# The opening of a fused feed-forward, attention, feed-forward kernel in another order

**Profile.** One profiled execution on the slowest core, in us unless ns is written; L12 is line 12 of the kernel. 1 busy time (PEld: TensorE's weight loads), 2 busy tenths in 40 slices (PEclk: granted clock), 3 DMA queues, 4 the chain that ended last, 5 costly groups with the idle time before them and its releaser, 6 DMA issues.

```text
span 776.6 us, 17535 instructions
## 1 busy us (share of the span) xinstructions
PE 730.9 (94%) x6846; PEld 250.7 (32%) x6846; DVE 694.6 (89%) x880; ACT 637.2 (82%) x1196; POOL 259.5 (33%) x525
## 2 busy tenths in 40 slices
PE   3998858999999999999999999999999999999994
PEld 1576311222222222222222222222222222224473
DVE  4768757999999999999999999999999999996383
ACT  2443744799999999999999999999999999999842
POOL 3433001255545455233323233323222222424221
PEclk9889955799999999999999999999999999999998
DMA  6000000000011011011000000000000000000000
GB/s 216 1 1 0 1 0 2 1 4 4 25 23 25 25 25 26 24 25 39 3 4 4 4 4 3 5 19 5 4 3 5 5 6 20 7 7 3 6 28 28
DMA packets 22674, 12.45 MB, mean 16 GB/s; under 512 B 13088, under 2 KB 21152, under 8 KB 22336
## 3 DMA queue, kind: packets, MB, share of 16 engines
q1 hardware_dynamic: 11328, 8.77, 4.0%
q0 software_dynamic: 9056, 2.04, 1.6%
q10 hardware_dynamic: 2208, 0.53, 0.3%
HBM read 7.34 MB, written 2.33 MB: 12 GB/s over the span
## 4 chain that ended last, share of the span: by engine, by line
DVE 65%; PE 24%; issue 4%; ACT 2%; DMA 1%; ACTq 1%; DVEq 1%; POOL 0%; POOLq 0%
DVE mh L812 59%; PE ps L1326 7%; PE ps L1313 4%; PE ps L1294 3%; PE ps L1214 2%; PE ps L1114 2%; PE ps L1190 2%; DMA biasB<-in_L_attn_bo_dram 1%; DVE ring L674 1%; PE ps L1173 1%; DVE xn L606 1%; ACT KT L1019 1%; DVE top L820 1%; PE ps L1180 1%; PE ps L1343 1%
## 5 line engine op out<-in xcount | busy, mean ns | idle before, releaser
L812 DVE TENSOR_REDUCE mh<-ps 128x2 f32<-128x1024 f32 x512 | 584.8, 1214 | 5.9 <-PE ps L1294 5.8
L1070 ACT ACTIVATE ring<-ps 128x512 f32<-128x512 f32 x1024 | 551.0, 600 | 33.6 <-PE ps L1313 15.0
L1326 PE MATMUL ps<-ring,Vx 128*32 128x256 f32 x4096 | 325.0, 392 | 0.9 <-ACT outT L1078 0.9
L1294 PE MATMUL ps<-KT,QT 48*128 48x512 bf16 x1024 | 210.0, 394 | 10.2 <-DVE mh L812 10.0
L1313 PE MATMUL ps<-QT,KT 51*128 51x512 bf16 x1024 | 212.4, 388 | 1.1
L1326 PEld LDWEIGHTS ps<-ring,Vx 128*32 128x32 f32 x4096 | 82.1, 108 | 156.9 <-ACT ring L1070 142.4
L1313 PEld LDWEIGHTS ps<-QT,KT 51*128 51x128 bf16 x1024 | 51.8, 92 | 219.2 <-ACT ring L1070 204.7
L542 POOL DMA_DIRECT2D rope<-outT x80 | 43.1, 544 | 179.9 <-ACT outT L1078 171.1
L531 POOL DMA_DIRECT2D QT<-mrow x128 | 72.0, 568 | 42.0 <-DVE mrow L829 38.5
L1294 PEld LDWEIGHTS ps<-KT,QT 48*128 48x128 bf16 x1024 | 50.0, 94 | 67.8 <-DVE mh L812 30.3
L519 POOL TENSOR_TENSOR mp<-zeros,top 128x8 bf16<-128x8 f32 x32 | 6.4, 200 | 193.7 <-DVE top L820 193.7
(11 more groups left out here) (132 smaller groups left out, 361.2 us busy)
## 6 DMA issues: line engine op xcount, KB each, us to landing
rope<-rope_tables SPq DMA_DIRECT2D x2, 1024.0 KB, 10.9
QT<-mrow SPq DMA_DIRECT2D x128, 0.8 KB
QT<-mrow POOLq DMA_DIRECT2D x128, 0.8 KB, 1.7
rope<-outT SPq DMA_DIRECT2D x80, 8.0 KB
rope<-outT POOLq DMA_DIRECT2D x80, 8.0 KB, 1.7
q_bounce<-XB SPq DMA_DIRECT2D x3, 384.0 KB, 2.4
QT<-q_bounce SPq DMA_DIRECT2D x18, 64.0 KB
QT<-q_bounce POOLq DMA_DIRECT2D x18, 64.0 KB, 3.2
```

The costliest lines, as they stand in the source:

```text
L812: v.tensor_reduce(mh[:, n // A_STEP % 2, :, q, kb], ps[:, bank:bank + 2, :], AX.X, ALU.max)\
L1070: a.activation(ring[:, n % PRING, :], ps[:, exp_bank(n), :], ACT.Exp, scale=SCALE).then_inc(p_ready, 1)
L1294: mm = t.matmul(ps[:, A0 + 2 * (n % 2) + h, :], QT[rows, j, at:at + P], KT[rows, j, kb * CS:(kb + 1) * CS], start=True, stop=True)
L1326: mm = t.matmul(ps[r:r + 32, PO, 0:QH], Vx[:, kt, col:col + 32], ring[:, (2 * n + h) % PRING, half * QH:(half + 1) * QH], start=(kt == 0), ...
```

**Starting point.**

- time, median of 3 runs: 779.21 us (777.72 to 780.5)
- span of the profiled execution: 776.6 us
- busy: TensorE, VectorE, ScalarE, GpSimd: 94%, 89%, 82%, 33% of the span
- chain that ended last: VectorE 65%, TensorE 24%, issue 4%, ScalarE 2%
- of it, the maxima of the attention (L812, VectorE): 59%

**Task.**

```python
def _absmean_core(W):
    gamma = jnp.mean(jnp.abs(W)) + EPS
    Ws = W / gamma
    Wq = jnp.sign(Ws) * jnp.minimum(jnp.round(jnp.abs(Ws)), 1.0)
    return (Wq, gamma)
...
def _L0_ffn_ref(x, W_fc, ln_w, ln_b, W_proj):
    h = jnp.einsum('btd,hd->bth', x, absmean(W_fc))          # 128 -> 512
    h = jax.nn.gelu(h, approximate=False)
    h = layernorm(h, ln_w, ln_b)
    return jnp.einsum('bth,dh->btd', h, absmean(W_proj))     # 512 -> 128
...
def _L0_attn_ref(x, wq, bq, wk, bk, wv, bv, wo, bo):         # 16 heads of 8
    q, k, v = (proj(w, bias) for w, bias in ((wq, bq), (wk, bk), (wv, bv)))
    q = q * cos + rotate_half(q) * sin
    k = k * cos + rotate_half(k) * sin
    scores = jnp.einsum('bhqd,bhkd->bhqk', q, k) / np.sqrt(HD)
    attn = jax.nn.softmax(scores, axis=-1)
    out = jnp.einsum('bhqk,bhkd->bhqd', attn, v).transpose(0, 2, 1, 3).reshape(b, s, HID)
    return out @ wo.T + bo

x = x + 0.5 * _L0_ffn_ref(_layernorm(x), W_fc, ln_w, ln_b, W_proj)
x = x + _L0_attn_ref(_layernorm(x), wq, bq, wk, bk, wv, bv, wo, bo)
x = x + 0.5 * _L0_ffn_ref(_layernorm(x), W_fc, ln_w, ln_b, W_proj)
```

**Modification.** ScalarE's wait for the small loads and its set-up copies stand in a function `set_up`, called after `take_xt(0)` instead of before it. The two rope tables are loaded when x and the small weights are in. `ln_w` gets a semaphore of its own. The warming matmuls are 7 instead of 10 and stand before the first weight transposes. Chunk 0 is normalised before the turned weights are copied, and the expand waits for that copy by a semaphore of its own. Only the ones columns of Vx are set, right after the scale of chunk 0 instead of after the first residual. The folding stands before chunk 1 is normalised, and some transposes and statistics change places with their neighbours.

```diff
--- before.py
+++ after.py
@@ -62,8 +62,8 @@
 LATE = {(NG - 2, 19): ("O", 0), (NG - 2, 23): ("O", 1), (NG - 2, 31): ("O", 2),
         (NG - 1, 11): ("F", 0), (NG - 1, 15): ("F", 1), (NG - 1, 23): ("F", 2)}
 
-WARM = 10
-W_DMAS = 10
+WARM = 7
+W_DMAS = 9
 
 QK_SEQ = ("K0", "Q0", "K1", "K2", "K3")
 UNIT_SEQ = ("K0", "Q0", "K1", "Q1", "K2", "Q2", "K3", "Q3")
@@ -201,6 +201,7 @@
         x0_in = sem("x0_in")
         x_in = sem("x_in")
         w_in = sem("w_in")
+        fold_w_in = sem("fold_w_in")
         wf_in = sem("wf_in")
         wp_in = sem("wp_in")
         rope_in = sem("rope_in")
@@ -213,6 +214,7 @@
         below_ready = sem("below_ready")
         tern_ready = sem("tern_ready")
         tern_turned = sem("tern_turned")
+        wfc_ready = sem("wfc_ready")
         act_setup = sem("act_setup")
         fold_in = sem("fold_in")
         folded = sem("folded")
@@ -337,6 +339,8 @@
             sp.dma_start(X[:, 0:CT, :], tokens[:, 0:CT, :]).then_inc(x0_in, 16)
             sp.dma_start(wpj_n[:, :], w_proj).then_inc(wp_in, 16)
             sp.dma_start(X[:, CT:NT, :], tokens[:, CT:NT, :]).then_inc(x_in, 16)
+            sp.wait_ge(x_in, 16)
+            sp.wait_ge(w_in, 16 * W_DMAS)
             for n in range(2):
                 sp.dma_start(rope[:, n, :], rope_dram[:, n, :]).then_inc(rope_in, 16)
 
@@ -451,11 +455,13 @@
                 pool.wait_ge(h_var, c + p * NC + 1)
                 g.tensor_tensor(rsh[:, :], var4[:, :], half_neg[:, :], ALU.pow).then_inc(h_rs, 1)
 
-            for c in range(NC):
+            ln_scale(0, 0, 0)
+            g.memset(Vx[:, :, 0:NH * VW].rearrange("p t (h n) -> p t h n", n=VW)[:, :, :, HD:VW], 1.0)
+            g.memset(Vx[:, :, NH * VW:VCOLS], 1.0).then_inc(v_set, 1)
+            for c in range(1, NC):
                 ln_scale(0, c, c)
             pool.wait_ge(wbar_ready, 2)
             residual(0, 0)
-            g.memset(Vx[:, :, :], 1.0).then_inc(v_set, 1)
             for c in range(NC):
                 hidden_scale(0, c)
                 if c + 1 < NC:
@@ -636,23 +642,21 @@
             row_stats(X, 0, 0)
             ternary(0)
             abs_rows(1)
+            norm_rows(0, X, 0, 0)
             dve.wait_ge(tern_turned, 1)
-            v.tensor_copy(WfcT[:, :], psb[:, TB, 0:H])
-            norm_rows(0, X, 0, 0)
+            v.tensor_copy(WfcT[:, :], psb[:, TB, 0:H]).then_inc(wfc_ready, 1)
             ternary(1)
             dve.wait_ge(x_in, 16)
             row_stats(X, 1, 1)
             dve.wait_ge(tern_turned, 2)
             v.tensor_copy(WpT[:, :, :], psb[:, TB, H:2 * H].rearrange("p (k d) -> p k d", k=KH)).then_inc(fold_in, 1)
-            norm_rows(0, X, 1, 1)
-            dve.wait_ge(w_in, 16 * W_DMAS)
+            dve.wait_ge(fold_w_in, 16)
             dve.wait_ge(fold_in, 1)
             for k in range(KH):
                 last = v.tensor_scalar(WpS[:, k, :], WpT[:, k, :], lnw[:, k:k + 1], None, ALU.mult)
             last.then_inc(fold_in, 1)
+            norm_rows(0, X, 1, 1)
             row_stats(X, 2, 2)
-            row_stats(X, 3, 3)
-            norm_rows(0, X, 2, 2)
             dve.wait_ge(folded, 1)
             v.tensor_scalar(wbar[:, :], ps[:, MB, 2 * P:3 * P], 1.0 / H, None, ALU.mult).then_inc(wbar_ready, 1)
             v.tensor_scalar(halfb[:, :], ps[:, MB, P:2 * P], 0.5, None, ALU.mult).then_inc(wbar_ready, 1)
@@ -661,6 +665,8 @@
                             ALU.subtract).then_inc(WpC_ready, 1)
             v.tensor_copy(biasT[:, :, :], ps[:, MB, 3 * P:4 * P].rearrange("p (n k r) -> p n k r", n=2, k=2)[:, :, :, 0])\
                 .then_inc(WpC_ready, 1)
+            row_stats(X, 3, 3)
+            norm_rows(0, X, 2, 2)
             norm_rows(0, X, 3, 3)
 
             def add_squares(n):
@@ -901,7 +907,7 @@
         def _(act):
             a = nc.scalar
             act.dma_start(lnw[:, :], ln_w.rearrange("(k p) -> p k", p=P), allow_slow_non_contiguous=True)\
-                .then_inc(w_in, 16)
+                .then_inc(fold_w_in, 16)
             act.dma_start(lnb[:, :], ln_b.rearrange("(k p) -> p k", p=P), allow_slow_non_contiguous=True)\
                 .then_inc(w_in, 16)
             for n, w in enumerate((wq, wk, wv, wo)):
@@ -917,16 +923,19 @@
                 for r in range(len(Q_PART)):
                     to = place[:, n, (Q_PART, K_PART)[n][r], :, :].rearrange("p a (h n) -> p a h n", h=2)
                     a.copy(to[:, :, :, HD * r:HD * (r + 1)], chosen)
-            act.wait_ge(w_in, 16 * W_DMAS)
-            for k in range(KH):
-                a.activation(lnbB[:, k, :], ones[:, :], ACT.Copy, scale=lnb[:, k:k + 1])
             half = HD // 2
-            for n in range(2):
-                at, to = (t[:, n, :].rearrange("p (h d) -> p h d", d=HD) for t in (biasB, biasR))
-                a.copy(to[:, :, 0:half], at[:, :, half:HD])
-                a.copy(to[:, :, half:HD], at[:, :, 0:half])
-            a.copy(wo_n[:, :].rearrange("p (h j d) -> p h j d", h=2, j=PAIRS),
-                   w_n[:, 3, :].rearrange("p (j h d) -> p h j d", j=PAIRS, h=2)).then_inc(act_setup, 1)
+
+            def set_up():
+
+                act.wait_ge(w_in, 16 * W_DMAS)
+                for k in range(KH):
+                    a.activation(lnbB[:, k, :], ones[:, :], ACT.Copy, scale=lnb[:, k:k + 1])
+                for n in range(2):
+                    at, to = (t[:, n, :].rearrange("p (h d) -> p h d", d=HD) for t in (biasB, biasR))
+                    a.copy(to[:, :, 0:half], at[:, :, half:HD])
+                    a.copy(to[:, :, half:HD], at[:, :, 0:half])
+                a.copy(wo_n[:, :].rearrange("p (h j d) -> p h j d", h=2, j=PAIRS),
+                       w_n[:, 3, :].rearrange("p (j h d) -> p h j d", j=PAIRS, h=2)).then_inc(act_setup, 1)
 
             def take_xt(n):
 
@@ -973,16 +982,17 @@
                 a.copy(WT[:, :, :], ps[:, WB, 2 * P:4 * P].rearrange("p (n d) -> p n d", n=2)).then_inc(w_ready, 1)
 
             take_xt(0)
+            set_up()
             gelus(0)
             take_xt(1)
             squares(0)
             copy_weights()
+            take_xt(2)
             gelu(1, 0)
             gelu(1, 1)
-            take_xt(2)
+            take_xt(3)
             gelu(1, 2)
             gelu(1, 3)
-            take_xt(3)
             squares(1)
             for n in range(2, NC):
                 gelus(n)
@@ -1217,24 +1227,25 @@
 
             pe.wait_ge(consts, 1)
             sum_abs(0)
+            warm(WARM, FC)
             turn_ternary(0)
             sum_abs(1)
-            warm(WARM, FC)
             put_xt(0)
+            pe.wait_ge(wfc_ready, 1)
             pe.wait_ge(xt_ready, 1)
             expand_block(0, 0)
             expand_block(0, 1)
             turn_ternary(1)
             expand_block(0, 2)
             expand_block(0, 3)
+            other_weights()
             put_xt(1)
-            other_weights()
             pe.wait_ge(xt_ready, 2)
             expand(1)
+            put_xt(2)
             contract(0)
-            put_xt(2)
+            put_xt(3)
             sum_squares(0)
-            put_xt(3)
             contract(1)
             expand(2)
             sum_squares(1)
```

**Estimate beforehand.** The first 60 us were taken as a passage from wait to wait with no engine full, then attention paced by VectorE's maxima, unchanged. So 779.2 - 12 + 0.8 = 768 us, with a range of 763 to 773.

**Outcome.** Change in run time: -1.0%.

| kernel | median | lowest to highest | ratio to before, 95% interval |
|---|---|---|---|
| before | 778.47 us | 777.34 to 780.5, 4 runs | |
| changed | 770.2 us | 768.5 to 771.63, 4 runs | 0.9895, 0.9875 to 0.9915 |

The kernel became 8.3 us faster by the medians. The span of the profiled execution went from 776.6 to 767.9 us, 8.7 less. The profiled execution is one of the four (770.04 us). The forecast was 768 us with a range of 763 to 773.

A forecast was written before the change was run, and what follows sets the result against it.

The forecast's parts named there:

- The first expand 6 us earlier: Chunk 0's copy ahead of the bias wait, at 12 to 13 us; first expand at 13 instead of 19.15, 6 us gained.
- The second gain: At the folded weights: chunk 3's rows no longer held 5.46 us; second contraction near 30 us, 12 earlier including the first 6.
- way to the other side: Slower kernel, chance 0.03: strided fill several times slower blocks chunk 0's rows; starved TensorE keeps low clock through feed-forward, ending 783 us.
- The hold of chunk 0's rows by the smaller fill: Smaller fill at 8.5 to 11 us, while chunk 0 is normalised, may hold it 1 to 2 us; already counted.
- 0.5 to 1 us given back behind the second contraction: Behind 42 us nothing changes, but joints that don't move along take 0.5 to 1 us off the gain.

**Why the prediction was right, and which of its terms was not.**

The main cause of the measured gain is that the wait for the bias loads no longer stands in front of ScalarE's copy of chunk 0: to remove that wait alone brought 4.8 to 6.7 of the 8.3 us. The first expand, TensorE's multiplication by the first rounded weights, starts at 13.01 us instead of 19.15, and from there TensorE's own list paces the kernel nearly up to the second contraction, the product that closes the network for chunk 1. That one starts 8.36 us earlier (33.60 instead of 41.96), and the kernel ended 8.3 us earlier (770.2 instead of 778.47 us).

**The first expand 6 us earlier: right, 6.14.** The prediction put it at 13 us, with the copy ahead of the wait and the transposes of chunk 0 right behind their rows. The wait for the biases is 3.84 us of it. Two parts of the change remove this wait, and each is enough. With only the copy put ahead of the set-up the kernel before took 773.44 us instead of 778.28. With only the rope tables loaded last it took 771.55, and the biases landed at 11.87 instead of 16.57 us. With both it took 771.61. So most of the gain was to be had with two moved lines, and the two don't add up. In the first two of these runs the first expand started at 15.31, in the third at 14.41. In the full change it starts at 13.01: there the transposes of chunk 0 start at 11.12 instead of 13.14 to 13.65, for they no longer queue behind ten warming matmuls. These are the other 2.3 us (15.31 less 13.01). The wait was worth more than its 3.84 us: in the profile with only the copy put first the second contraction came 7.2 us earlier (34.73), 3.6 us of it since TensorE did the work between in 16.60 us instead of 20.18, at a higher clock.

**The second gain, predicted at another 6 us: this is the term that was mis-sized, it measured 2.2.** The prediction read 5.46 us for chunk 3's rows, held by GpSimd's fill of Vx, as time on the path, and put the second contraction near 30 us. The rows were on the chain of waits of the kernel before, but TensorE had work of its own beside them: its first contraction ran from 32.41 us for 3.74 us, and at the sum of squares behind it TensorE waited only for what was left:

```profile
32.41 3.74 PE L1173 MATMUL ps<-WpC,ring 128*128 128x129 f32 x32
...
38.45 1.79 PE L1180 MATMUL ps<-ones,ring 128*128 128x1 f32 x8 [1.87 <-DVE ring L674]
```

From the first expand to the second contraction TensorE has the same work in every kernel here, in another order. In the profiles, in us:

| kernel | stretch | length | TensorE busy | not busy |
|---|---|---|---|---|
| before | 19.15 to 41.96 | 22.81 | 20.18 | 2.63 |
| changed | 13.01 to 33.60 | 20.59 | 18.44 | 2.15 |
| before, copy of chunk 0 first | 15.31 to 34.73 | 19.42 | 16.60 | 2.82 |
| changed, whole fill at its old place | 11.42 to 30.80 | 19.38 | 17.00 | 2.38 |
| changed, ones columns at that place | 11.72 to 30.26 | 18.54 | 16.56 | 1.98 |

TensorE stood idle for 2.63 us of the 22.81, so at that clock no other order of the work could win more than that in this stretch. From 13 to 30 us there would have been 17 us, where TensorE's work alone took 18.44, and 16.56 to 17.00 where its clock was at the upper level nearly throughout. Of the 2.2 us that the stretch became shorter, idle time is 0.5. The other 1.7 is the same work done in less time, that is the clock: the eight instructions of the first expand took 6.60 us before and 6.11 in the changed kernel, the sum of squares 1.79 and 0.95, the transposes of chunk 3 1.09 and 0.60. The prediction's sum had no such term, so most of this 2.2 us is luck.

With the fill of the whole of Vx back at its old place the changed kernel took 768.54 us, no slower than 770.2 without. VectorE's rows again stood 5.52 us, but TensorE had a contraction of 3.74 us beside them and waited only 1.47 us. With the ones columns filled at that same place TensorE waited 0.15 us, and the contraction started at 30.26 instead of 30.80, although the first expand had started 0.3 us later (11.72 and 11.42): 0.8 us is what the smaller fill is worth, by one profile of each. The chain of waits of the changed kernel shows what paces it there, start, us, what:

```profile
13.01 3.75 PE ps L1124 x4
16.76 0.43 PE ps L1145 x4
17.19 2.16 PE ps L1124 x4
19.34 0.89 PE ps L1153 x8
20.24 0.89 PE ps L1155 x8
21.13 0.36 PE ps L1159 x4
21.49 0.59 PE ps L1162 x4
22.08 0.45 PE ps L1117 x4
22.55 0.60 ACT QT L944
...
23.19 3.70 PE ps L1124 x8
26.89 0.44 PE ps L1117 x4
27.33 3.59 PE ps L1183 x32
```

From 13.01 to 30.92 us all but 0.6 us of ScalarE's copy and some hundredths of issue are TensorE's. From 30.92 to 33.60 it is ScalarE's gelus and a copy: the gelus of chunk 1 wait until the first contraction has read what they overwrite. A hold of VectorE beside such a chain costs only what sticks out of it. Freeing another engine shortens a stretch by no more than the idle time of the engine that fills it, and that is where 6 us were counted.

**TensorE's clock, not in the sum.** The first four expand instructions take 3.75 us in the changed kernel and 1.96 to 1.98 in the three runs that put the copy first, put the tables last, or put the fill back. That is 1.8 us that the changed kernel could still have had. The kernel before took 3.78 us for them, so against it the four instructions gained next to nothing. The prediction named a low clock only in its way to the other side. The warming matmuls show the two levels, 1.2 and 2.4 GHz: seven of them took 3.15 us here, 0.45 each, and six of the same form ahead of the second contraction took 1.45, 0.24 each. The Trainium skill, in "TensorE: Matmul & The Clock Gate", section "What's actually happening", says that the throttled state is the default and that activity releases it; the lengths of this case agree.

**The hold of chunk 0's rows by the smaller fill, predicted at 1 to 2 us: right, 1.1.** Four rows took 2.25 us instead of 1.11. This part of the change costs time. With the ones columns filled behind the first residual instead, the kernel took 768.16 and 768.46 us in two sets, where the changed kernel took 770.2 and 770.88. The page "SBUF — State Buffer" of the Trainium skill, section "Who interferes with whom", says that `tensor_scalar` in its two-port mode and a GpSimd instruction exclude each other for a whole instruction. The trace agrees: the four rows ended 0.65 us behind the end of the fill wherever it stood beside them (11.07 and 10.41 us in the changed kernel, 27.34 and 26.69 with the whole fill back).

**0.5 to 1 us given back behind the second contraction: too much, it was nothing.** The lead was 8.36 us at that contraction. The first maxima of the attention start 8.5 us earlier and the last 8.7. That holds for these two profiles: without any warming matmuls the next expand started 1.06 us ahead of the changed kernel's, and the first maxima 1.7 us behind (87.1 and 85.4), with a granted clock of 0.66 from 70 to 80 us where the changed kernel had 1.00.

**The way to the other side** needed a strided fill several times slower than the whole one. It took 1.80 and 0.31 us against 3.73.

With the measured 8.4 us in place of the forecast 12 the prediction's own sum gives 779.2 - 8.4 + 0.8 = 771.6 us, and 770.8 without the 0.8 that was not given back; 770.2 was measured, from a kernel before at 778.47 and not 779.2. The range of 763 to 773 held it since the 6 us at the first expand were right and the error of the second term, 3.8 us, was smaller than the 5 us that the range left on that side.

What stays open: the parts of the change that move the folding, chunk 1's rows and the transposes of chunks 2 and 3 were not run by themselves. The table gives a hint: with the whole fill at its old place the stretch took 19.42 us in the old order and 19.38 in the new one, so the new order gained nothing there that one profile of each can show. What makes the clock fall in one execution and not in the next is open too, and each profile is one execution: with the copy first it took 771.3 us where the median is 773.4, with the ones columns at the old place 764.9 where it is 768.2. And 4.9 us came from six fillers of which the rows at 33 to 38 us explain 1.3 to 1.7; the profiled executions show 3.0 in all, with a granted clock of 1.00 instead of 0.93 from 38 to 60 us, and the rest is the difference between medians and profiled executions.

**What to carry to other kernels.**

Where one engine's own work fills the chain of waits, holds of other engines beside it are worth only what sticks out: before counting on a hold, look how long that engine stands idle in the stretch. Two changes that remove the same wait bring its price once. A fill on GpSimd can stop VectorE's copies for its whole length, so its place counts more than its size: put it where another engine is the bound, and look at which instructions it meets at the new place. Short idle times of TensorE in front of long matmul work are worth filling: six small matmuls in one gap of 1.5 us were worth 4.9 us here.

**What the runs showed of the hardware that was not expected.**

- The granted clock in the profile reads 1.00 in the first stretch of an execution, also where every length is that of half speed. From 10 to 16 us the changed kernel shows 1.00 with 3.75 us for four expand instructions, which take 1.96 at full speed. There the lengths are to be read and not the column.
- The same idle time doesn't always bring the same clock. TensorE waited 1.47 or 1.48 us ahead of the second contraction in five profiles: in three the clock fell behind it (the changed kernel twice, and the one with the ones columns one place later), and in two it did not (with fillers in the opening, and without any warming). The kernel with the ones columns where the whole fill had stood waited 1.05 us there in both of its profiles, and the contraction behind took 3.84 us in one and 5.48 in the other. Single times of that kernel lay up to 5.8 us apart (764.94 to 770.76). With six fillers in that gap they lay 0.6 us apart (765.7 to 766.28) in four runs.
- Taking 2 MB out of the way of the small loads brought the biases 4.7 us earlier (16.57 to 11.87), and the tables themselves then took 6.3 us to land instead of 10.9 (6.1 in the changed kernel).
